# Input projection beside the sort, attention bounds behind the first layer's gathers, loads over 16 partitions

## The diff under test

The two tails of the edge loads, one partition of 672 edges each, become 16 partitions of 106 edges each (96 full rows instead of 97 ahead of them). `project_input` is no stage any more: its programs for SyncE, ScalarE and TensorE stand at the head of the sort's programs, and VectorE computes the seven groups' inverse deviations between joint stages (at stage 3, 10, 17, ... 45). Sums and squares of a row are taken by ScalarE with accumulation instead of VectorE's batch statistics, and ScalarE normalises. The product with `Wl[0]` stays in on-chip memory as `u`, unscaled. A new stage, `first_rows`, scales `u` by `dinv` for the table (five groups on ScalarE, two on VectorE) and by `root` for the sums. The attention list's 49 gathers are issued by GpSimd after the first layer's own, and VectorE counts the bounds at the start of the second layer. Several small tensors move into the shared region.

```diff
-def sort_lists(nc, t, region, src, dst, edge_index):
+def sort_lists(nc, t, region, u, src, dst, edge_index, x, W_in, b_in, Wl):
...
-        high_turned = sb("high_turned", [P, LISTS, COLS // 2])
-        high_back = sb("high_back", [P, LISTS, COLS // 2])
+        high_turned, high_back = (space(3)[:, k, :].rearrange("p (l s) -> p l s", l=LISTS) for k in range(2))
...
+        beside = project_input(nc, t, c, lambda n: sem("in_" + n if not n.startswith(DMA_DONE) else n), region[:, 4 * LISTS * COLS:], u, ps, x, W_in, b_in, Wl)
...
@@ -202,13 +203,16 @@
 
         @block.sync
         def _(sp):
-            whole, rest = divmod(E_GNN, COLS)
             sp.dma_start(node[:, 1, :], edge_index[1, :].rearrange("(p s) -> p s", p=P)).then_inc(edges_in, 16)
             sp.dma_start(other[:, 1, :], edge_index[0, :].rearrange("(p s) -> p s", p=P)).then_inc(edges_in, 16)
             sp.wait_ge(clear, SET + 1)
+            whole = E_GNN // COLS // SPREAD * SPREAD
+            rest = (E_GNN - whole * COLS) // SPREAD
+            assert whole * COLS + SPREAD * rest == E_GNN
             for tile, arr in ((node, src), (other, dst)):
                 sp.dma_start(tile[0:whole, 0, :], arr[0:whole * COLS].rearrange("(p s) -> p s", s=COLS)).then_inc(edges_in, 16)
-                sp.dma_start(tile[whole:whole + 1, 0, 0:rest], arr[whole * COLS:E_GNN].rearrange("(p s) -> p s", p=1)).then_inc(edges_in, 16)
+                sp.dma_start(tile[whole:whole + SPREAD, 0, 0:rest], arr[whole * COLS:E_GNN].rearrange("(p s) -> p s", p=SPREAD)).then_inc(edges_in, 16)
+            beside.sync(sp)
...
         @block.tensor
         def _(pe):
+            beside.tensor(pe)
...
         @block.scalar
         def _(act):
+            beside.scalar(act)
...
+            beside.set_eps(ve, v)
...
-            at = 0
+            at, stages = 0, 0
             for k in range(1, FREE + 1):
                 if k < FREE:
                     ch.link(negate_for(flat(bufs[at]), k))
@@ -289,6 +296,9 @@
                 for j in reversed(range(k)):
                     ch.link(stage(flat(bufs[1 - at]), flat(bufs[at]), 1 << j))
                     at = 1 - at
+                    stages += 1
+                    if stages % GRP == 3 and stages // GRP < NG:
+                        beside.inverse(ve, v, ch.link, stages // GRP)
 
             at = [at, at]
 
...
-def node_bounds(nc, t, c, sem, tag, list_dram, space, whole, whole_i, shifted_ps):
-
-    COUNTED = 7
+def node_bounds(nc, t, c, sem, tag, list_dram, space, less_space, whole, whole_i, shifted_ps):
+
...
-    less = c.enter_context(nc.sbuf_tensor(tag + "less", [P, COUNTED, P], F32))
+    less = less_space.rearrange("p (b e) -> p b e", e=P)
...
-        firsts = sb("firsts", [P, LISTS, NB])
-        total = sb("total", [P, LISTS, NB])
-        whole = sb("whole", [P, LISTS, NB])
+        firsts = take(LISTS, NB)
+        total = take(LISTS, NB)
+        whole = take(LISTS, NB)
...
-def project_input(nc, t, second, gat_list, x, W_in, b_in, Wl, table):
+def project_input(nc, t, c, sem, space, u, ps, x, W_in, b_in, Wl):
+    at = [0]
+    def take(n):
+        at[0] += n
+        assert at[0] <= space.shape[1]
+        return space[:, at[0] - n:at[0]]
+    sb = lambda n, s, d=F32: c.enter_context(nc.sbuf_tensor("in_" + n, s, d))
+    xs = take(NB * D).rearrange("p (a b) -> p a b", b=D)
+    normT = take(2 * GRP * D).rearrange("p (k c n) -> p k c n", k=2, c=DC)
+    hT = take(2 * GRP * D).rearrange("p (k c n) -> p k c n", k=2, c=DC)
+    copied = take(GRP * D).rearrange("p (a b) -> p a b", b=D)
+    squares = take(GRP * D).rearrange("p (a b) -> p a b", b=D)
+    w = take(DC * D).rearrange("p (c d) -> p c d", d=D)
+    wl = take(DC * D).rearrange("p (c d) -> p c d", d=D)
+    b = sb("b", [P, DC])
+    eps = sb("eps", [P, 1])
+    total, less_mean, spread, std, var, rstd, shift = (sb(n, [P, NG, GRP]) for n in ("total", "less_mean", "spread", "std", "var", "rstd", "shift"))
+    pair = lambda bank: ps[:, bank:bank + 2, :].rearrange("p a b -> p (a b)")[:, 0:GRP * P]
+    made_ps = ps[:, 4:8, :].rearrange("p a b -> p (a b)")[:, 0:GRP * D]
+    half = lambda j: ps[:, 4 + j // 2, (j % 2) * D:(j % 2 + 1) * D]
+    x_in = [sem(f"x_in{i}") for i in range(NG)]
+    weights_in, b_in_done = sem("weights_in"), sem("weights_in_b")
+    (eps_ready, total_ready, mean_ready, squared, std_ready, rstd_ready, norm_ready, turned, turned_sb, projected, projected_sb, made,
+     stored) = (sem(n) for n in ("eps_ready", "total_ready", "mean_ready", "squared", "std_ready", "rstd_ready", "norm_ready", "turned",
+                                 "turned_sb", "projected", "projected_sb", "made", "stored"))
+    programs = Tensors()
+    programs.stored = stored
+    def sync(sp):
+        blocks = x.rearrange("(b p) d -> p b d", p=P)
+        load = lambda i: sp.dma_start(xs[:, i * GRP:(i + 1) * GRP, :], blocks[:, i * GRP:(i + 1) * GRP, :]).then_inc(x_in[i], 16)
+        load(0)
+        sp.dma_start(w[:, :, :], W_in.rearrange("(c p) d -> p c d", p=P)).then_inc(weights_in, 16)
+        sp.dma_start(wl[:, :, :], Wl[0].rearrange("(c p) d -> p c d", p=P)).then_inc(weights_in, 16)
+        load(1)
+        sp.dma_start(b[:, :], b_in.rearrange("(c p) -> p c", p=P), allow_slow_non_contiguous=True).then_inc(b_in_done, 16)
+        for i in range(2, NG):
+            load(i)
+    def scalar(act):
+        def statistics(i):
+            act.wait_ge(x_in[i], 16)
+            for j in range(GRP):
+                if i > 0 and j == 0:
+                    act.wait_ge(squared, SET + i)
+                last = nc.scalar.activation(copied[:, j, :], xs[:, i * GRP + j, :], ACT.Copy, accum_out=total[:, i, j:j + 1])
+            last.then_inc(total_ready, 1)
+            act.wait_ge(total_ready, SET + i + 1)
+            nc.scalar.activation(less_mean[:, i, :], total[:, i, :], ACT.Copy, scale=-1.0 / D).then_inc(mean_ready, 1)
+            act.wait_ge(mean_ready, SET + i + 1)
+            for j in range(GRP):
+                last = nc.scalar.activation(squares[:, j, :], xs[:, i * GRP + j, :], ACT.Square, bias=less_mean[:, i, j:j + 1],
+                                            accum_out=spread[:, i, j:j + 1])
+            last.then_inc(squared, 1)
+            act.wait_ge(squared, SET + i + 1)
+            if i == 0:
+                act.wait_ge(eps_ready, SET + 1)
+            nc.scalar.activation(std[:, i, :], spread[:, i, :], ACT.Sqrt, scale=1.0 / D, bias=eps[:, 0:1]).then_inc(std_ready, 1)
+        def normalise(i):
+            act.wait_ge(rstd_ready, SET + i + 1)
+            for j in range(GRP):
+                xj = xs[:, i * GRP + j, :]
+                last = nc.scalar.activation(xj, xj, ACT.Identity, scale=rstd[:, i, j:j + 1], bias=shift[:, i, j:j + 1])
+            last.then_inc(norm_ready, 1)
+        def turn(i, k):
+            act.wait_ge(turned, SET + i * DC + k + 1)
+            if i > 1:
+                act.wait_ge(projected, SET + (i - 1) * DC)
+            nc.scalar.activation(normT[:, i % 2, k, :], pair(0), ACT.Copy).then_inc(turned_sb, 1)
+        def project(i, m):
+            act.wait_ge(projected, SET + i * DC + m + 1)
+            act.wait_ge(b_in_done, 16)
+            if i > 1:
+                act.wait_ge(made, SET + i - 1)
+            copy_and_sum(nc, hT[:, i % 2, m, :], pair(2), i, t.col_sum[:, m, i:i + 1], 1.0, b[:, m:m + 1]).then_inc(projected_sb, 1)
+        def store(i):
+            act.wait_ge(made, SET + i + 1)
+            nc.scalar.activation(u[:, i * GRP:(i + 1) * GRP, :].rearrange("p a b -> p (a b)"), made_ps, ACT.Copy).then_inc(stored, 1)
+        statistics(0)
+        for i in range(NG + 2):
+            if i + 1 < NG:
+                statistics(i + 1)
+            if i < NG:
+                normalise(i)
+            for k in range(DC):
+                if i < NG:
+                    turn(i, k)
+                if 0 <= i - 1 < NG:
+                    project(i - 1, k)
+            if i >= 2:
+                store(i - 2)
+    def tensor(pe):
+        def turn(i, k):
+            if k == 0:
+                pe.wait_ge(norm_ready, SET + i + 1)
+            pe.wait_ge(turned_sb, SET + i * DC + k)
+            for j in range(GRP):
+                last = nc.tensor.transpose(pair(0)[:, j * P:(j + 1) * P], xs[:, i * GRP + j, k * P:(k + 1) * P], t.ident_f[:, :])
+            last.then_inc(turned, 1)
+        def project(i, m):
+            pe.wait_ge(turned_sb, SET + (i + 1) * DC)
+            pe.wait_ge(projected_sb, SET + i * DC + m)
+            for lo, hi in ((0, 512), (512, GRP * P)):
+                for k in range(DC):
+                    last = nc.tensor.matmul(pair(2)[:, lo:hi], w[:, k, m * P:(m + 1) * P], normT[:, i % 2, k, lo:hi],
+                                            start=(k == 0), stop=(k == DC - 1))
+            last.then_inc(projected, 1)
+        def multiply(i):
+            pe.wait_ge(projected_sb, SET + (i + 1) * DC)
+            pe.wait_ge(stored, SET + i)
```

(177 more changed lines are left out.)

47 lines of the change are left out of this document (removed).

## The computation

```python
N_NODES, EPS = 6250, 1e-05                       # the graph part; x is 6250 x 256, src/dst 100000 edges sorted by dst
deg = segment_sum(ones(rows.shape), rows) + 1.0  # rows = src, cols = dst
dinv = rsqrt(deg)[:, None]
h = x @ W_in + b_in                              # x after a layer norm without weights
for l in range(4):
    msg = segment_sum((h * dinv)[cols], rows) * dinv
    global_ctx = mean(h, axis=0) @ Wg[l] + bg[l]
    z = relu((h + msg) @ Wl[l] + bl[l] + global_ctx)
    h = layernorm(z) * gamma[l] + beta[l]
x = x + h
# then graph attention over 131072 edges scores four experts per row, the best two are mixed:
# x = x + sum over experts of gate * (gelu(norm(x) @ W1[e] + b1[e]) @ W2[e] + b2[e])
```

## Where the time went without the edit

| | before |
|---|---|
| time, median of three | 6716.38 us (6715.64 to 6716.48) |
| the profiled execution | 6710.6 us |
| its span | 6708.9 us |
| GpSimd (POOL) busy | 4155.1 us, 62% |
| TensorE (PE) busy | 3543.6 us, 53% |
| VectorE (DVE) busy | 2747.7 us, 41% |
| ScalarE (ACT) busy | 1938.6 us, 29% |
| chain that ended last | POOL 15%, issue 5%, DVE 1%, DMA 1% |

### Profiler output for the unedited kernel

The page is one execution under the profiler, slowest core; times in us unless marked ns, Lnnn a source line. Parts: engine busy times, 40 slices in busy tenths (PEclk is TensorE's granted clock), DMA queues, the critical chain, the costliest instruction groups (busy, mean ns, idle before and its releaser), DMA issues. The chain is left out here.

```text
span 6708.9 us, 60181 instructions
## 1 busy us (share of the span) xinstructions
PE 3543.6 (53%) x11172; PEld 2667.1 (40%) x11173; DVE 2747.7 (41%) x6944; ACT 1938.6 (29%) x4583; POOL 4155.1 (62%) x4384
## 2 busy tenths in 40 slices
PE   0213565555656655565555565555553566666520
PEld 0112444444544444454444454444443344444310
DVE  7993333333533333343333353333347222222226
ACT  0001233333433333343333353333332111111100
POOL 0014377777377777637777727777763777777771
PEclk9556777777777777777777777777775788888755
DMA  0002233333233333323333323333333111211134
GB/s 11 0 27 88 74 105 105 105 105 105 77 109 105 105 105 105 94 92 105 105 105 104 105 79 105 105 105 105 105 87 106 43 41 42 49 42 42 41 106 150
DMA packets 322097, 569.27 MB, mean 85 GB/s; under 512 B 85021, under 2 KB 213445, under 8 KB 321849
## 3 DMA queue, kind: packets, MB, share of 16 engines
q0 software_dynamic: 189632, 431.11, 23.2%
q1 hardware_dynamic: 132344, 136.89, 6.1%
HBM read 487.05 MB, written 80.66 MB: 85 GB/s over the span
## 5 line engine op out<-in xcount | busy, mean ns | idle before, releaser
L938 POOL DMA_INDIRECT region<-gnn_table,gnn_idx x3136 | 2967.9, 946 | 1422.0 <-issue 954.1
L1049 PE MATMUL g_ps<-region,g_hot 128*128 x6656 | 2332.0, 527 | 1638.6 <-SPq L917 1608.2
L1049 PEld LDWEIGHTS g_ps<-region,g_hot 128*128 128x128 f32 x6656 | 1795.5, 276 | 2175.4 <-issue 1794.4
L1113 DVE TENSOR_TENSOR region<-region,g_ps 128x256 f32 x3328 | 1399.8, 421 | 2444.4 <-PE g_ps L1049 1993.1
L947 ACT ACTIVATE g_away<-iota_f,gnn_node 128x128 f32<-128x128 f32 x3328 | 1017.1, 388 | 2476.1 <-PE g_ps L1049 2450.4
L1415 POOL DMA_INDIRECT x_got<-gat_table,gat_idx x1024 | 980.6, 958 | 312.1 <-issue 312.1
L1476 PE MATMUL x_ps<-region 128*128 128x448 f32 x896 | 409.7, 618 | 388.0 <-ACT region L1526 382.7
L953 ACT ACTIVATE g_hot<-g_away 128x1024 f32<-128x1024 f32 x416 | 439.6, 1057 | 13.1
L1476 PEld LDWEIGHTS x_ps<-region 128*128 128x128 f32 x896 | 194.4, 221 | 590.3 <-ACT region L1526 402.4
L1579 DVE TENSOR_TENSOR x_e<-x_got,x_adst 128x128 f32<-128x128 f32 x32 | 9.4, 294 | 956.6 <-DMA x_got<-gat_table,gat_idx 956.6
L1488 PE MATMUL x_ps<-region 128*128 128x256 f32 x1568 | 345.1, 381 | 24.4 <-DVE region L1609 24.4
(11 more groups left out here) (341 smaller groups left out, 2100.7 us busy)
## 6 DMA issues: line engine op xcount, KB each, us to landing
region<-gnn_table,gnn_idx POOLq DMA_INDIRECT x3136, 2.7
y<-region SPq DMA_DIRECT2D x28, 896.0 KB, 4.2
region<-y SPq DMA_DIRECT2D x28, 896.0 KB, 11.3
gnn_table<-region SPq DMA_DIRECT2D x21, 896.0 KB, 4.1
x_got<-gat_table,gat_idx POOLq DMA_INDIRECT x1024, 2.4
res<-x_run SPq DMA_DIRECT2D x32, 384.0 KB, 2.6
gnn_table<-in_rows SPq DMA_DIRECT2D x7, 896.0 KB, 4.0
a_xg<-in_x SPq DMA_DIRECT2D x7, 896.0 KB
```

The source lines that it names most:

```text
L938: gp.indirect_dma_start(out=got[:, n % GOT_RING, :], out_offset=None, in_=table, in_offset=bass.IndirectOffsetOnAxis(ap=t.gnn_idx[:, n:n + ...
L1049: last = nc.tensor.matmul(half(4 * k, j), hot[:, k, j, :], got[:, bass.ds(slot[j], 1), :].rearrange("p a b -> p (a b)"), start=True, stop= ...
L1113: ins = v.tensor_tensor(m, m, half(4 * k, j), ALU.add)
```

## Measured

The edit saved 2.2% of the run time.

The changed kernel takes 6566.99 us (6565.83 to 6568.46), the kernel before 6716.3 us beside it: ratio 0.9778, 95% interval 0.9761 to 0.9795, 149.3 us less. In a second timing on another chip it took 6561.4 us beside 6710.3 us, 148.9 us less. The forecast was 6543 us, 173 us less. The profiled execution of the changed kernel took 6568.46 us. The spans of the two profiles, 6708.9 and 6566.5 us, lie only 142.4 us apart, because the kernel before was profiled in an execution of 6710.6 us and took 6716.3 us beside the changed kernel: totals are compared by the times taken beside one another, and the profiles are used for single stages.

What follows compares the result with a forecast made beforehand. Stages separated by barriers set the span, with VectorE the limit in the sort. 6716.4 − 178 (stage) − 23 (loads) + 8 (small operations) + 20 (waits), moved bounds 0, gave 6543 us, range 6515 to 6580.

Steps and rivals of the forecast that it cites:

- The stage that goes: Ahead of the layers' first gather: about 218 us removed, a 40 us stage scaling 49 blocks instead; gain 178 us.
- The waiting inside the sort: VectorE in the sort: waiting for deviations and for TensorE's transposes behind the projection, 20 us, between 0 and 55.
- the pace: Projection beside the sort: about 25 us a group, against 18 us for seven joint stages of VectorE.
- Two groups' work left after the last inverse: End of the projection: what TensorE still has to do before the sort's transposes; part of the 20 us of waiting.
- The small operations: VectorE in the sort: seven times about 1.2 us of small added work, 8 us.
- The loads: Before the sort: VectorE's 32.75 us wait for the last load, of one partition, shrinks by about 23 us.
- The moved bounds: Layers: 49 gathers, 61 us, fit GpSimd's idle time; VectorE's 22 us of bounds is covered by queued gathers; cost 0.
- The other side: Sort: projection's waits run in series, its 190 us come back whole, about 6733 us; chance of slower 0.02.

## Review

### Why the gain was 149 us and not 173 us

The forecast was 6543 us, between 6515 and 6580 us, 173 us less than before. The kernel took 6566.99 us, inside that range and 24 us above the forecast.

**The main cause.** The kernel became faster because a stage of 218 us ahead of the layers (projection, product, table and attention bounds) became one of 29 us, 189 us less, and because the sort starts 26.5 us earlier. It pays 62 us for that inside the sort: with the projection left out of the changed kernel 64.7 us more were gained. Some 48.7 of the 149 us depend on moving the attention bounds, 28.6 us on the loads, each as measured by undoing it alone.

**How the error adds up.** VectorE's waits inside the sort came 35 us above the forecast, and about 4 us were lost in the layers, for which it had nothing. The stage of 29 us (11 us better), the earlier start of the sort (3.5 us better) and the small operations (1 us better) took about 16 us of that back. That the total stayed in the range is in part luck: the waits lay at the upper end of what was allowed for them, and without these 16 us the time would have been about 6583 us, above the range.

**The stage that goes: right in kind, 11 us too careful.** The forecast took 40 us for the scaling stage, with seven stores of 4.0 us one behind the other. Measured are 28.7 us. The stores ran together: DMA moved 335 to 347 GB/s, all 16 engines busy, from 596 to 608 us, and at that rate the seven stores, 6.4 MB, need some 19 us in all. The columns are the stretch and its length, the busy time of TensorE, its weight loads, VectorE, ScalarE and GpSimd, the granted clock, the DMA share and GB/s:

```profile
600.00:604.00 4.00, 0.00 (x0) 0.00 (x0) 3.04 (x2) 0.00 (x0) 0.00 (x0) 0.50 1.03 343
```

**The waiting inside the sort: the term that was missed.** The forecast put 20 us on VectorE's waits, between 0 and 55; they were 54.9 us: 17.1 for deviations, the roots that ScalarE computes and VectorE inverts, and 37.8 at the sort's first transposes. Two steps behind the 20 us failed.

First, the pace. A group was taken as 25 us from the old stage. There VectorE took the statistics and normalised, and ScalarE was busy 6.8 us of 25 (619 to 644 us). In the new place ScalarE does both and is busy 15.9 us of a turn, and a turn takes 29 us.

Second, the tail. "Two groups' work left after the last inverse" was too little: ScalarE was then still in the turn that normalises the group before the last, and 66 us of its chain were left, from 157.6 to 223.7 us, while VectorE had 27 us of joint stages left (158.8 to 185.6 us). Even by the forecast's own rates, two groups are 50 us against ten joint stages of 2.5 us, which leaves 25 us of waiting in the tail alone; the 20 us did not follow from them. The pace explains only part of the miss: with half of the product left out a turn took 25.6 us, about the forecast's 25, and VectorE still waited 34.5 us (9.4 for deviations, 25.1 at the transposes).

ScalarE's timeline in the changed kernel shows one turn, from one store of `u` to the next (the operations with an accumulator, a pair for each of 14, are left out):

```profile
120.73 1.66 ACT L748 ACTIVATE u<-sort_ps 128x1792 f32<-128x1792 f32 x1 [4.94 <-PE sort_ps L787]
...
149.07 1.66 ACT L748 ACTIVATE u<-sort_ps 128x1792 f32<-128x1792 f32 x1 [4.94 <-PE sort_ps L787]
150.63 0.41 ACT L712 ACTIVATE region<-region 128x256 f32<-128x256 f32 x1
...
157.38 0.30 ACT L724 ACTIVATE in_std<-in_spread,in_eps 128x7 f32<-128x7 f32 x1
157.58 3.54 ACT L730 ACTIVATE region<-region,in_shift,in_rstd 128x256 f32<-128x256 f32 x7
162.96 0.92 ACT L737 ACTIVATE region<-sort_ps 128x896 f32<-128x896 f32 x1 [1.84 <-PE sort_ps L770]
168.03 1.01 ACT L861 ACTIVATE region<-sort_ps,in_b 128x896 f32<-128x896 f32 x1 [4.15 <-PE sort_ps L778]
169.03 0.91 ACT L737 ACTIVATE region<-sort_ps 128x896 f32<-128x896 f32 x1
172.55 1.01 ACT L861 ACTIVATE region<-sort_ps,in_b 128x896 f32<-128x896 f32 x1 [2.62 <-PE sort_ps L778]
178.60 1.66 ACT L748 ACTIVATE u<-sort_ps 128x1792 f32<-128x1792 f32 x1 [4.94 <-PE sort_ps L787]
180.16 3.54 ACT L730 ACTIVATE region<-region,in_shift,in_rstd 128x256 f32<-128x256 f32 x7
```

A turn takes 28.3 to 29.5 us (the stores of `u` come at 120.73, 149.07 and 178.60 us), of which ScalarE spends 6.7 us (150.63 to 157.38) on statistics and then waits for TensorE four times, 13.6 us in all. Where VectorE does not wait, 18.5 us lie between two inverses (67.56 and 86.06 us). The root of the last group is ready at 157.6 us, but its own normalisation starts at 180.16 us, when the turn of the group before has ended; then come one turn without statistics (to 200.13 us) and two shorter ones (to 213.86 and 221.99 us). TensorE's and ScalarE's programs name the sort's transposes and copies only behind all of it, so VectorE, done with the joint stages at 185.6 us, stands still until 225.47 us. That the two engines form one chain was shown from both sides: with ScalarE's sums and squares left out the kernel took 25.3 us less, with half of TensorE's product left out 23.6 us less. Had one engine alone set the pace, one of the two would have changed nothing. TensorE's granted clock explains little of the longer turn: it was 0.82 and 0.77 in the two turns above (120.7 to 178.6 us), 0.81 in a turn of the old stage (619 to 644 us), and 0.92 in the tail (180 to 224 us).

**The small operations: right.** The forecast took 8 us for VectorE's seven inverses; they cost the sort 7 times 1.0 us (29.15 to 30.14 us for the first group), 7 us.

**The loads: right in size, wrong in cause.** The forecast took 23 us off a wait for "the last load, of one partition". The start of the sort came 26.5 us earlier, and undoing the edit in the changed kernel cost 28.6 us. But the one-partition tails are 2.6 KB each. What VectorE waited for were the two loads of 97 partitions ahead of them, 388 KB each. Busy time of the kernel before over 26 us of that wait:

```profile
14.00:40.00 26.00, 0.00 (x0) 0.00 (x0) 0.00 (x0) 0.00 (x0) 0.00 (x0) 1.00 0.06 26
```

The changed kernel's loads of 96 partitions, with the time from issue to landing, and busy time while they ran:

```profile
region<-in_src SPq DMA_DIRECT2D x1, 384.0 KB, 4.1
region<-in_dst SPq DMA_DIRECT2D x1, 384.0 KB, 4.8
```

```profile
8.00:10.00 2.00, 0.00 (x0) 0.00 (x0) 1.18 (x13) 0.00 (x0) 0.00 (x0) 1.00 0.98 383
```

A share of 0.06 is one of 16 DMA engines, and 26 GB/s over 26 us is 0.68 MB, which only the large loads hold. With 96 partitions they landed 4.1 and 4.8 us after their issue, and the loads of 16 partitions took no longer than 4.9 us. The Trainium skill, "DMA: Bandwidth & Descriptors", section "Why a DMA increments its semaphore by 16 and not by 1", says that a transfer is split over the largest number of engines up to 16 that divides its slowest dimension: 97 leaves one engine, 96 and 16 leave all. This trace agrees, with a DMA share of 0.06 before and 0.98 after. A separate run with 96 full rows and the tails still on one partition was not made, so what the tails alone cost is not measured.

**The moved bounds: right, but for a few us.** The forecast gave them no cost, because 49 gathers of 1.25 us fit in GpSimd's pause between two layers. The pause for the new table ahead of the second layer fell from 105 us to 40 us, and with the bounds back ahead of the layers the kernel took 48.7 us more. VectorE's count, taken as 22 us and as hidden, took 20 us in the kernel before (742.5 to 762.6 us); at the head of the second layer it did cost something. In the changed kernel of the second timing that layer took 1088.6 us from first gather to first gather, against 1085.6 us in the kernel before and 1084.9 us with the bounds ahead. Three gathers there began while VectorE compared two operands from SBUF and took 1.68 to 1.70 us instead of 0.94 us, 2.2 us in all:

```profile
1700.91 1.09 DVE L362 TENSOR_TENSOR region<-g_near,node_key 128x896 f32<-128x896 f32 x1
1701.13 1.68 POOL L965 DMA_INDIRECT region<-gnn_table,gnn_idx  x1 [0.30 <-issue]
...
1703.12 0.94 POOL L965 DMA_INDIRECT region<-gnn_table,gnn_idx  x1 [0.30 <-issue]
```

Most of the 4 us lost behind the first gather lies in this layer. It is not settled to the last us: the run without the projection had the same three gathers, but waited 1.4 us less for its next table (103.43 instead of 104.87 us) and took 1085.7 us for the layer.

**The other side.** The forecast's way to a slower kernel, all of the projection back in series in the sort, would have cost 190 us there. A third of that came, 62 us.

### What to carry to other kernels

Work hidden beside a stage must be sized as a chain through all the engines that hand it around, in its new division of labour: here a turn of 29 us against the 18.5 us that the stage it is hidden beside gave. Ask also what the hidden programs' engines are needed for next; a tail that stands ahead of that stage's own instructions in an engine's program turns into a wait: here 38 us. When a stage goes, look for what had been hidden under it: here 61 us of gathers on GpSimd had to find another pause, or a third of the gain (48.7 of 149 us) would have gone.

### What the runs showed of the hardware

A load of 97 partitions ran at 26 GB/s on a sixteenth of the DMA engines, and VectorE waited 32.75 us for the pair of them; the same data in 96 and 16 partitions landed within 5 us of each issue.

In the run without the projection GpSimd filled 128x12544 numbers in 10.55 us, and a VectorE operation on eight numbers per partition, which took 0.17 us in the other kernels, lasted until the fill had ended:

```profile
5.98 10.55 POOL L219 MEMSET u<- 128x12544 f32 x1
...
8.85 0.14 DVE L264 TENSOR_SCALAR sort_bit<-sort_gray 128x1 int32<-128x1 int32 x1
9.03 7.53 DVE L265 TENSOR_SCALAR sort_sign<-sort_bit 128x8 f32<-128x8 int32 x1
...
16.59 1.23 DVE L270 TENSOR_SCALAR region<-region 128x2048 int32<-128x2048 int32 x1
```

The operations on one number ahead of it were not held: 0.14 us at 8.85 us, beside the same fill. The fill ended at 16.53 us and the held operation at 16.56 us. The Trainium skill, "SBUF — State Buffer", section "Who interferes with whom", says that VectorE's modes with two ports share them with GpSimd, and that whoever comes second waits for the whole instruction; the 7.53 us agree with that, though no run shows in which mode that operation ran. It delayed that run's sort by 2 us, so the projection's cost of 64.7 us is, if anything, too low.

With the bounds put back beside the scaling of the rows, GpSimd's gathers took 1.63 us instead of 0.94 us while VectorE multiplied two operands from SBUF, and 0.94 us again at 604.82 us, although the stores of the table ran on to about 609 us. The gathers of the second layer shown above were held in the same way, with no table store under way beside them, while gathers beside VectorE's sums with one operand in PSUM kept 0.95 us (1723.37 us, beside sums from 1722.74 us on). In the Trainium skill, "SBUF — State Buffer", the section "Who interferes with whom" names VectorE instructions with two inputs in SBUF as contending with what GpSimd reads; the coincidence in time in two places agrees, and no run took the products or the comparisons away.
